# Two softmaxes: scores recomputed less their maximum, and turns by 64-row halves

## What was changed

For the twice-taken softmax (`not once`) the scores are made a second time. GpSimd writes the negated maximum, in three bf16 parts, into the query lanes beside ones in the key lanes; a transposing DMA turns them (shiftedT); the second product gives scores less their maximum in two banks of their own (`less`), and the first exponential reads them without a bias. Scores now run four pairs ahead, in two banks instead of four, and the exponentials two. A step of TensorE is two units: all turns of both heads by 64-row halves, then two scores, then two differences, then a value product. A bank of the turns holds 64 key rows' worth of both heads. The lanes have two buffers, their turned form one.

```diff
-    LAG = 3 if once else 2
+    LAG, EXP_LAG = (3, None) if once else (4, 2)
...
-    NA, NK = (3, 3) if once else (4, 2)
-    NS, NF, NR = 3, 3, 4
+    NA, NK = (3, 3) if once else (2, 2)
+    NS, NF, NR = 3 if once else 2, 3, 4
...
+        less = [pb(f"m{i}", [P, 512]) for i in range(0 if once else 2)]
...
-        lanesT = sb("lanesT", [P, 2, 2, PB, L], BF16)
+        lanesT = sb("lanesT", [P, 2 if once else 1, 2, PB, L], BF16)
...
 def bank_free(n):
     if n >= NA:
-        pe.wait_ge(s.max_ready if once else s.first_ready, n - NA + 1)
+        pe.wait_ge(s.max_ready, n - NA + 1)
...
+def scores_less_maximum(g, t):
+    j, pair = divmod(g, PB)
+    if t == 0:
+        pe.wait_ge(shift_turned[g % 2], 16 * (g // 2 + 1))
+    n = PU * g + 2 * t
+    if n:
+        pe.wait_ge(s.first_ready, n)
+    for a in range(2):
+        pe.matmul(less[a][:], shiftedT[rows_of(a), g % NS, t * P:(t + 1) * P],
+                  lanesT[rows_of(a), turned_buffer(j), 1, pair, :], start=True, stop=True).then_inc(s.shifted_psum, 1)
...
-def by_keys(p, i, a):
-    n = PU * p + 2 * i + a
-    if n >= NK:
-        pe.wait_ge(s.probs_ready, n - NK + 1)
-    pe.wait_ge(s.normal_ready, NORMS_BY_DVE * (p + 1))
-    pe.wait_ge(s.rest_ready, p + 1)
-    for t in range(TB):
-        last = pe.transpose(st[n % NK][:, t * P:(t + 1) * P],
-                            first[:, p % NF, 2 * t + a, i * P:(i + 1) * P], G.ident[:])
-    last.then_inc(s.keys_psum, 1)
+def by_keys(p, i):
+    n = PU * p + 2 * i
+    if n:
+        pe.wait_ge(s.probs_ready, n)
+    if i == 0:
+        pe.wait_ge(s.normal_ready, NORMS_BY_DVE * (p + 1))
+        pe.wait_ge(s.rest_ready, p + 1)
+    for a in range(2):
+        for t in range(TB):
+            for half in range(2):
+                rows = slice(half * HALF, (half + 1) * HALF)
+                u = a * TB + t
+                last = pe.transpose(st[half][:, u * HALF:(u + 1) * HALF],
+                                    first[rows, p % NF, 2 * t + a, i * P:(i + 1) * P], G.ident[rows, rows])
+                if u == PU - 1:
+                    last.then_inc(s.keys_psum, 1)
...
+                        if once:
+                            of_head = pT[:, n + c % 2, :]
+                        else:
+                            of_head = pT[:, n:n + 2, c % 2 * L // 2:(c % 2 + 1) * L // 2].rearrange(
+                                "p h (t q) -> p t h q", q=HALF)
...
 for g in range(LAG):
     for t in range(TB):
         scores(g, t)
+    if not once and g >= 2:
+        for t in range(TB):
+            scores_less_maximum(g - 2, t)
...
+                            if a == 0:
+                                by_keys(p, i)
                             if a == 0 and p + LAG < PAIRS:
                                 scores(p + LAG, i)
-                            by_keys(p, i, a)
+                            if a == 0 and p + EXP_LAG < PAIRS:
+                                scores_less_maximum(p + EXP_LAG, i)
...
 def first_exp(n):
-    act.wait_ge(s.max_ready, n + 1)
+    act.wait_ge(s.shifted_psum, n + 1)
...
-    act.activation(first[:, g % NF, n % PU, :], sa[n % NA][:], ACT.Exp, bias=neg_max[:, n:n + 1],
+    act.activation(first[:, g % NF, n % PU, :], less[n % 2][:], ACT.Exp,
                    accum_out=sum1[:, n % (NR * PU):n % (NR * PU) + 1]).then_inc(s.first_ready, 1)
...
-                        probs(n)
-                        if not once and p + LAG < PAIRS:
-                            first_exp(n + LAG * PU)
+                        if once:
+                            probs(n)
+                        elif slot_no % 2 == 0:
+                            probs(n)
+                            probs(n + 1)
+                        if not once and p + EXP_LAG < PAIRS:
+                            first_exp(n + EXP_LAG * PU)
```

More of the change, by code:

```diff
@@ L1974, in narrow_prepare @@
         loads += [(G.nwo[:], inp[R + "Wo"]), (G.nbo[:], row_layout(inp[R + "bo"])), *((G.rope[:, :, :, h], inp["rope"]) for h in range(2))]
-    G.lanes = [sb(f"lanes{i}", [P, 2, H * TB, LANE], BF16) for i in range(2 if k == 1 else 1)]
+    G.lanes = [sb(f"lanes{i}", [P, 2, H * TB, LANE], BF16) for i in range(2)]
     G.v_pad = [sb(f"v_pad{i}", [P, H * TB, 32]) for i in range(2)]
@@ L2015, in narrow_attention @@
     QUADS = PAIRS // 2
-    NA, NK = (3, 3) if once else (4, 2)
-    NS, NF, NR = 3, 3, 4
+    NA, NK = (3, 3) if once else (2, 2)
+    NS, NF, NR = 3 if once else 2, 3, 4
+    RING = 8
     FIRST = 2
@@ L2021, in narrow_attention @@
     NORMS_BY_DVE = 2
+    HALF = P // 2
     PRODUCTS_AT = (0, 4) if once else (1, 5)
-    QKV_AT = ((6, 3), (6, 6), (7, 2), (7, 3))
-    QKV_ADDED_AT = ((6, 4), (6, 7), (7, 2), (7, 4))
-    SPLIT_AT = ((1, 4), (1, 6), (1, 7), (2, 1), (2, 2), (2, 3)) if once else ((1, 1), (1, 3), (1, 5), (1, 7), (2, 1), (2, 3))
+    QKV_AT = ((6, 3), (6, 6), (7, 2), (7, 3)) if once else ((6, 4), (6, 6), (7, 2), (7, 4))
+    QKV_ADDED_AT = ((6, 4), (6, 7), (7, 2), (7, 4)) if once else ((6, 5), (6, 7), (7, 3), (7, 5))
+    SPLIT_AT = ((1, 4), (1, 6), (1, 7), (2, 1), (2, 2), (2, 3)) if once else ((0, 1), (0, 3), (0, 5), (0, 7), (1, 1), (1, 3))
+    LANES_AT = 3 if once else 2
     with ExitStack() as ctx:
@@ L2033, in narrow_attention @@
                        "probs_ready pv_done sums_ready sumsT_psum out_ready first_ready inverse_ready normal_ready rest_ready "
-                       "aoT_psum aoT_ready proj_psum x_added rest_made")
+                       "aoT_psum aoT_ready proj_psum x_added rest_made shifted_psum lanes_last")
         sa = [pb(f"a{i}", [P, 512]) for i in range(NA)]
         st = [pb(f"t{i}", [P, 512]) for i in range(NK)]
+        less = [pb(f"m{i}", [P, 512]) for i in range(0 if once else 2)]
         o_ps, ot_ps = pb("o", [P, L]), pb("ot", [P, TB, P])
@@ L2043, in narrow_attention @@
         qkv = sb("qkv", [P, 3, PB * PU, W8])
-        lanesT = sb("lanesT", [P, 2, 2, PB, L], BF16)
-        neg_max = sb("neg_max", [P, UNITS])
+        lanesT = sb("lanesT", [P, 2 if once else 1, 2, PB, L], BF16)
+        neg_max = sb("neg_max", [P, UNITS if once else RING * PU])
         pT = sb("pT", [P, NP, L])
         oT, ao, rs = sb("oT", [P, L]), sb("ao", [P, TB, H, W8]), sb("rs", [P, TB, QH])
+        shiftedT, sr = sb("shiftedT", [P, NS, L], BF16), sb("sr", [P, PU])
+        shift_turned = (s.shift_turned0, s.shift_turned1)
         if once:
-            shiftedT = sb("shiftedT", [P, NS, L], BF16)
-            shift_turned = (s.shift_turned0, s.shift_turned1)
             ra, rb, rc = (sb(n, [P, 2 * PB, PU, 4]) for n in ("ra", "rb", "rc"))
-            sr, t1 = sb("sr", [P, PU]), sb("t1", [P, TB, D])
+            t1 = sb("t1", [P, TB, D])
             aoT, minus = sb("aoT", [D, L]), sb("minus", [P, TB])
@@ L2067, in narrow_attention @@
         head_of = lambda n: 1 - n % 2 if once else n % 2
-        column = lambda n: n - n % 2 + head_of(n)
+        column = lambda n: (n - n % 2 + head_of(n)) if once else n % (RING * PU)
+        turned_buffer = lambda j: j % 2 if once else 0
+        PARTS = (slice(FIRST, PB),) if once else (slice(FIRST, 4), slice(4, PB))
+        part_turned = (s.lanes_turned, s.lanes_last)[:len(PARTS)]
         with nc.Block() as block:
@@ L2075, in turn_lanes @@
                     sp.wait_ge(s.hi_copied, j + 1)
-                    if once and j:
+                    if j:
                         sp.wait_ge(s.shift_cleared, j)
-                    if j:
+                    if j and once:
                         sp.wait_ge(s.score_psum, PU * PB * (j - 1) + 1)
@@ L2085, in part_of_lanes @@
                 def part_of_lanes(j, pairs, done):
+                    if not once and j:
+                        sp.wait_ge(s.shifted_psum, PU * (PB * (j - 1) + pairs.stop))
                     rows = slice(pairs.start * PU, pairs.stop * PU)
                     for w in range(2):
-                        sp.dma_start_transpose(lanesT[:, j % 2, w, pairs].rearrange("p g (t k) -> p (g t) k", k=P),
+                        sp.dma_start_transpose(lanesT[:, turned_buffer(j), w, pairs].rearrange("p g (t k) -> p (g t) k", k=P),
                                                lanes_of(j)[:, w, rows].rearrange("p n c -> p (n c)")
@@ L2095, in turn_shifted @@
                     if g >= 2:
-                        sp.wait_ge(s.keys_psum, PU * (g - 2) + 1)
+                        if once:
+                            sp.wait_ge(s.keys_psum, PU * (g - 2) + 1)
+                        else:
+                            sp.wait_ge(s.shifted_psum, PU * (g - 1))
                     sp.dma_start_transpose(shiftedT[:, g % NS, :].rearrange("p (t k) -> p t k", t=TB),
@@ L2100, in turn_shifted @@
                                            ).then_inc(shift_turned[g % 2], 16)
-                rest = slice(FIRST, PB)
                 load(sp)
@@ L2105, in _ @@
                 turn_lanes(0)
[L2106 to L2109, removed]
+                for pairs, done in zip(PARTS, part_turned):
```

(73 more changed lines are left out.)

## What the kernel has to compute

```python
q, k, v = x @ Wq.T + bq, x @ Wk.T + bk, x @ Wv.T + bv      # 16 heads of width 8
scores = jnp.einsum('bhqw,bhkw->bhqk', q, k) / jnp.sqrt(jnp.asarray(W, x.dtype))
scores = jax.nn.softmax(scores, axis=-1)
scores = jax.nn.softmax(scores, axis=-1)
h = jnp.einsum('bhqk,bhkw->bhqw', scores, v)
```

## Baseline

| what | value |
|---|---|
| median of 3 runs | 2635.18 us |
| the profiled execution | 2625.39 us, its span 2623.7 us |
| TensorE matmul, busy share of the span | 83% |
| VectorE / ScalarE / GpSimd, busy share of the span | 74% / 68% / 38% |
| 2200 to 2300 us: TensorE matmul, VectorE, ScalarE, GpSimd busy | 88.62, 82.87, 97.34, 52.35 us of 100 |
| 2200 to 2300 us: granted TensorE clock | 1.00 |

### One profiled run, no edit

One profiled execution on the slowest core, in us unless ns is written; L12 is line 12 of the kernel. 1 busy time (PEld: TensorE's weight loads), 2 busy tenths in 40 slices (PEclk: granted clock), 3 DMA queues, 4 the chain that ended last, 5 costly groups with the idle time before them and its releaser, 6 DMA issues. The chain is left out here.

```text
span 2623.7 us, 47720 instructions
## 1 busy us (share of the span) xinstructions
PE 2190.3 (83%) x15155; PEld 1122.4 (43%) x15155; DVE 1943.4 (74%) x5751; ACT 1793.1 (68%) x4548; POOL 998.2 (38%) x1519
## 2 busy tenths in 40 slices
PE   3868786658888879599999999997868888888888
PEld 2446454412222236344444444445334444444453
DVE  4547637769899958677777778767678888888766
ACT  2234324338788774478887878885489999999965
POOL 2644363354464432600000000006655555555537
PEclk8789596769999997799999999999889999999999
DMA  4420514024224200100000000000020011111001
GB/s 141 115 83 22 149 47 129 8 44 87 53 55 87 55 11 1 33 1 2 2 1 2 1 2 2 2 1 1 7 65 18 17 34 33 33 33 33 1 1 33
DMA packets 227640, 94.85 MB, mean 36 GB/s; under 512 B 175746, under 2 KB 215490, under 8 KB 227394
## 3 DMA queue, kind: packets, MB, share of 16 engines
q1 hardware_dynamic: 220864, 83.46, 13.0%
q0 software_dynamic: 3584, 7.58, 1.0%
q10 hardware_dynamic: 2946, 0.77, 0.1%
HBM read 30.66 MB, written 19.17 MB: 19 GB/s over the span
## 5 line engine op out<-in xcount | busy, mean ns | idle before, releaser
L2348 DVE TENSOR_REDUCE s_neg_max<-s_ps_a 128x1 f32<-128x512 f32 x1024 | 661.2, 683 | 142.7 <-PE s_ps_a L2151 130.3
L2623 ACT ACTIVATE s_pT<-s_ps_t 128x512 f32<-128x512 f32 x1024 | 644.3, 660 | 119.2 <-PE s_ps_t L2185 99.2
L2614 ACT ACTIVATE s_first<-s_ps_a,s_neg_max 128x512 f32<-128x512 f32 x512 | 411.9, 805 | 13.9 <-DVE s_neg_max L2348 13.6
L2539 POOL TENSOR_SCALAR s_first<-s_first,s_rec 128x512 f32<-128x512 f32 x384 | 300.9, 799 | 283.3 <-DVE s_rec L2354 283.1
L2197 PE MATMUL s_ps_t<-ident,s_first 128*128 128x128 f32 x2048 | 313.7, 284 | 64.0 <-ACT s_pT L2623 51.1
L2993 DVE CUSTOM_DVE_ANT_0 s_e<-s_ps_a,w_alibi 128x128 f32<-128x128 f32 (+3 forms) x512 | 225.7, 488 | 127.2 <-PE s_ps_a L2829 126.8
L2151 PE MATMUL s_ps_a<-s_lanesT 64*128 64x512 bf16 x1024 | 270.4, 398 | 37.0 <-DMA s_lanesT<-n_lanes 21.4
L2197 PEld LDWEIGHTS s_ps_t<-ident,s_first 128*128 128x128 f32 x2048 | 220.6, 141 | 160.7 <-ACT s_pT L2623 117.2
L2215 PE MATMUL s_ps_o<-s_pT,n_v_pad 128*32 128x512 f32 x2048 | 272.8, 606 | 12.3 <-ACT s_oT L2629 12.3
L3101 ACT ACTIVATE s_e<-s_e,s_neg_max 128x128 f32<-128x128 f32 (+3 forms) x512 | 281.9, 563 | 0.0
L3109 ACT ACTIVATE s_pT<-s_ps_t 128x384 f32<-128x384 f32 (+1 forms) x320 | 156.3, 532 | 115.4 <-PE s_ps_t L2856 89.4
(11 more groups left out here) (430 smaller groups left out, 4134.2 us busy)
## 6 DMA issues: line engine op xcount, KB each, us to landing
s_y_rows<-s_zeros SPq DMA_DIRECT2D x4, 2048.0 KB, 10.4
s_parts<-s_y_rows SPq DMA_DIRECT2D x32, 256.0 KB, 4.0
s_token_rows<-s_rows SPq DMA_DIRECT2D x2, 2176.0 KB, 10.5
s_Wi<-L_ffn_experts_inter SPq DMA_DIRECT2D x2, 1792.0 KB, 15.6
x<-L_attn_x SPq DMA_DIRECT2D x4, 512.0 KB, 8.3
out<-x SPq DMA_DIRECT2D x8, 256.0 KB, 2.3
s_lanesT<-n_lanes SPq DMA_TRANSPOSE x64, 4.6
s_shiftedT<-n_lanes SPq DMA_TRANSPOSE x64, 2.4
```

The lines of the kernel that those rows point to most:

```text
L2348: dve.tensor_reduce(neg_max[:, column(n):column(n) + 1], sa[n % NA][:], AX.X, ALU.max, negate=True).then_inc(s.max_ready, 1)
L2539: do.free(pool.tensor_scalar(f, f, rec1[:, n:n + 1], 1.0, ALU.mult, ALU.mult))
L2614: act.activation(first[:, g % NF, n % PU, :], sa[n % NA][:], ACT.Exp, bias=neg_max[:, n:n + 1], accum_out=sum1[:, n % (NR * PU):n % (NR * ...
L2623: act.activation(pT[:, n % NP, :], st[n % NK][:], ACT.Exp).then_inc(s.probs_ready, 1)
```

## Expected

The prediction took ScalarE to bound the second narrow attention. It summed 2635 - 46 (bias) + 17 (start) + 18 (waiting) = 2624 us, then stated 2622 us, range 2588 to 2660 us.

## Timing with the edit

New time over old: 1.0051, so slower.

The changed kernel takes 2643.21 us (median of 18 runs, 2631.91 to 2657.22); the kernel before took 2629.79 us in 18 runs on the same chips. The ratio is 1.0051 (95% interval 1.0032 to 1.0070): half a per cent slower, by about 13 us. The profiled execution took 2651.11 us, its span 2649.2 us (before: 2625.39 and 2623.7).

The account below looks back on a forecast made before the run.

Parts of the forecast that it names:

- ScalarE sets the pace: Second narrow attention: ScalarE hardly waits, doing one first and one second exponential per 1.20 us, 605 us over 512 units.
- TensorE's trade of cheaper turns for second scores is no gain: Second narrow attention: cheap turns by halves and added score products about cancel on TensorE, which isn't the limit.
- The bias costs 0.09 us a unit: First exponential on ScalarE: dropping the bias column saves 0.09 us a unit, 46 us off 512 units.
- 18 us of new waiting: Main loop: VectorE's splits and normalisations hold up scores, then TensorE, in order, holds up differences; 18 us more.
- The new waiting comes from the fewer banks, and from turns that wait for both copies: Main loop: two banks each for scores and differences, and half-turns awaiting both copies, underlie the 18 us of waiting.
- maximum, score and exponential run in lockstep at 2.45 us for two units: Loop, strongest slower case: single buffers force 2.45 us a step, stage 627 us, kernel 2674 us; slower overall had chance 0.22.
- The filling costs 17 us: Stage start: first exponential waits for pair 0's maxima, GpSimd, a transposing DMA and scores of pairs 1 and 2; 17 us.
- Nothing changes outside the stage: Other stages, including the last: unstated assumption; the forecast sum has no term for them.

## Afterwards

### Why the prediction was wrong

Forecast was a small gain (2622 us, against 2635 us in three runs of the kernel before); measured was a small loss, 2643.21 us against 2629.79, with the time inside the range. **The main cause is the start of the stage.** In the kernel before, the first second exponential came 41.2 us after the stage's first statistics, in the changed kernel after 66.5 us. These 25.4 us of filling outweigh the 21.2 us that the loop behind it gains, from its first second exponential to its last. With four banks for the first scores, the differences interleaved with them, and the first division earlier, the filling fell to 49.7 us, the loop stayed at 584.8 us, and the kernel went back to the time of the one before (ratio to it 0.9987, 0.9957 to 1.0016).

The second cause lies behind the loop: the unchanged last stage ran longer at the low clock, 13.1 us in the traces. With throw-away products put in at the end of the changed stage alone, the filling left as it was, the kernel also went back to the time of the one before (ratio 1.0007, 0.9979 to 1.0036). With both repairs it was faster (0.9957, 0.9937 to 0.9978).

The steps one by one:

- *ScalarE sets the pace, and TensorE's trade of cheaper turns for second scores is no gain.* This held. ScalarE was busy 390.44 us of 400 before. With a bias column put back on the changed kernel, its loop went from 584.3 to 602.5 us, against 605.6 before: halved turns and second scores leave 3 us.
- *The bias costs 0.09 us a unit, and all 46 us come off the engine that binds, less 18 us of new waiting.* The mechanism was right, the size off: the loop gained 21 us where 28 were forecast. In 400 us of steady loop ScalarE's busy time fell from 1.172 to 1.098 us a unit (390.44 us for 333 units, 382.16 us for 348); over 512 units that is 38 us and not 46. Its idle time rose by 0.023 us a unit, 12 us and not 18. The 5 us still missing lie outside these 400 us.
- *The new waiting comes from the fewer banks, and from turns that wait for both copies.* This is not shown. In the changed kernel ScalarE's waits are indeed for the turns (14.9 us of 400). But in the old kernel without any bias (its scores scaled to zero) the loop took 580.8 us, 25 us less than 605.6, although nothing else was changed: with four banks, and turns unit by unit, the old order has about the same floor, near 1.14 us a unit, and there ScalarE waits most for the maxima (13.2 us). What holds either loop stays open. VectorE's work and its waits for scores fill 97.9% of the time there (345.01 and 46.4 us of 400) and 97.5% in the changed kernel (344.51 and 45.6 us), but also 97.6% in the kernel before (334.98 and 55.3 us), where ScalarE set the pace; so this sum doesn't tell. Halving the value product in three of four cases left the loop of the trace at 582.3 us, but the clock fell in parts of it and the kernel's time fell to 2632.66 us (ratio 0.9988), so the value product isn't ruled out either.
- *At worst, maximum, score and exponential run in lockstep at 2.45 us for two units.* In the loop this didn't come: two units took 2.30 us.
- *The filling costs 17 us.* The term was mis-sized: 25.4 us. The wait for GpSimd and the DMA was seen; that two banks make score and maximum alternate, at 1.99 us for two units, was not applied to the filling. With four banks, at the same clock level, such a step took 1.19 us in the repaired filling, and 1.45 us in the kernel before, where first exponentials free the banks (six steps from 1909.04 to 1917.74 us).
- *Nothing changes outside the stage.* This was taken for granted, and it is the term that missed by most. The unchanged last stage took 106.9 us with its surroundings instead of 93.8 us, since TensorE's clock stayed at the low level for over 30 us of it, and before for some 4 us. In all four traces of kernels with the changed stage's end that part took 106.1 to 106.9 us; in all three with the old end or one close to it, 92.1 to 93.8; in all four with throw-away products added at the changed end, 91.1 to 94.5. Each is one execution. With products only behind the last value product and the repaired filling the kernel took 2612.47 us, ratio 0.9929 (0.9902 to 0.9955). What in the new end keeps the clock low is open: TensorE was busy 8.96 of the last 15 us before the last stage, before 11.16, and a kernel with the old order and 10.18 us showed no slow start (92.1 us).

The Trainium skill, page "ScalarE: Activation LUTs", section "What ACT_TABLE_LOAD costs", adds about 93 ns for a pointer operand. The rows agree as to the instruction: the first exponential took 624 ns on average without bias and 738 with one, while the second, which has none in either kernel, went from 608 to 630, so some 92 ns of the difference are left to the bias. What the kernel gets of it they set: 18 to 25 us over 512 units, 36 to 48 ns each.

The forecast by terms was -28 for the loop (-46 + 18), +17 for the filling and nothing for the rest, -11 us or 2624 us (2622 was then stated); the traces give -21 + 25 + 13 = +17, the medians +13.

### What to carry to other kernels

A cost that is paid once is worth as much as its length: price the filling step by step, with the banks and the order that hold there, before setting it against a small gain per step. When an instruction on the binding engine gets shorter, don't count on the whole of it; here about half of the saving reached the loop, and taking the cost out of the old kernel alone would have shown it. And compare the stages behind a change too: here the same code ran 13 us longer, at the low clock level.

### What the runs showed that was not expected

- TensorE was shown busy for all of the 20 us from 2552 to 2572 us in the changed kernel (10.00 of 10 us twice), and the granted clock stayed at 0.50 throughout; at the same point of the stage in the kernel before, also 10.00 of 10 us busy, it was 1.00. The Trainium skill, page "TensorE: Matmul & The Clock Gate", section "What's actually happening", has the gate follow how busy TensorE has been; the rows here show that a busy share as a profile prints it doesn't tell the level.
- Twelve throw-away bf16 products, about 3 us of TensorE while other engines finished the stage (four of them before the last turns of the sums and eight behind), went with 91.1 us from the last second exponential to the kernel's end, where the same kernel without them took 106.9.
- A kernel without any bias and one with a second set of score products run their loops at nearly the same pace, 580.8 and 584.3 us, although TensorE's busy time in 400 us differs (362.22 and 336.52 us).
